# Packed early tables, moved low-rank products and a new order of the first attention in a two-layer language-model tower

## The diff under test

The early tables come in packed form: projection and fusion weights in one transfer, embedding and fusion weights in another, the identity, the norm's parameters and the index column in a third, all low-rank factors in a fourth. The table of ones is filled on the chip. The low-rank products 2, 3 and 4 are issued one step later among the norm's steps. The warming products at the start are 8, and 4 more after the first product. The variance is taken with 64 columns of ones and not with one. Orders of the first attention are new on all engines, and its rounding ends with chunk 4; chunk 5 is done in the norm behind it, chunks 6 and 7 in the quantised feed-forward, whose TensorE waits at first for six chunks alone. The addition of beta on GpSimd comes after the second power, and the attention waits for it only where it adds to the residual.

```diff
-FILLERS = 10
+FILLERS, WAITING = 8, 4
+VAR_COLS = 64
...
-                mm = pe.matmul(self.spread_ps[:, t:t + 1], self.s.sq[:, k, t * P:(t + 1) * P], self.s.c["ones"][:, 0:1],
+                mm = pe.matmul(self.spread_ps[:, t * VAR_COLS:(t + 1) * VAR_COLS], self.s.sq[:, k, t * P:(t + 1) * P], self.s.c["ones"][:, 0:VAR_COLS],
...
         norm.square(act)
+        if beside_act is not None:
+            beside_act(act)
...
-        project(0, 0); project(1, 0); lora_product(0); scores(0, 0); project(0, 1); project_v(); project(1, 1); turn_probs(0)
-        scores(1, 0); turn_probs(1); turn_probs(2); lora_product(1); turn_probs(3); scores(1, 1); turn_probs(4); turn_probs(5)
-        turn_probs(6); values(0, 0); turn_probs(7); turn_probs(8); spread_sums(0); turn_probs(9); values(1, 0); turn_probs(10)
+        project(0, 0); project(1, 0); lora_product(0); scores(0, 0); project_v(); project(0, 1); project(1, 1); scores(1, 0)
+        turn_probs(0); turn_probs(1); lora_product(1); scores(1, 1); turn_probs(2); turn_probs(3); turn_probs(4); turn_probs(5)
+        turn_probs(6); values(0, 0); turn_probs(7); turn_probs(8); turn_probs(9); values(1, 0); spread_sums(0); turn_probs(10)
         turn_probs(11); spread_sums(1); values(1, 1); project_out(0); project_out(1)
...
-        keep_qk(0, 0); keep_qk(1, 0); exps(0, 0); exps(0, 1); keep_qk(0, 1); keep_v(); exps(0, 2); keep_qk(1, 1); exps(0, 3)
-        keep_probs_t(0); magnitude(0); exps(1, 0); keep_probs_t(1); magnitude(1); keep_probs_t(2); keep_probs_t(3); exps(1, 1)
-        keep_probs_t(4); keep_probs_t(5); magnitude(2); exps(1, 2); keep_probs_t(6); keep_out(0); keep_probs_t(7); exps(1, 3)
-        keep_probs_t(8); keep_probs_t(9); magnitude(3); keep_probs_t(10); keep_probs_t(11); magnitude(4); magnitude(5)
-        keep_out(1); magnitude(6); magnitude(7)
+        keep_qk(0, 0); keep_qk(1, 0); exps(0, 0); exps(0, 1); keep_v(); keep_qk(0, 1); exps(0, 2); magnitude(0); exps(0, 3)
+        keep_probs_t(0); keep_probs_t(1); keep_qk(1, 1); exps(1, 0); magnitude(1); exps(1, 1); keep_probs_t(2); keep_probs_t(3)
+        magnitude(2); keep_probs_t(4); exps(1, 2); keep_probs_t(5); keep_out(0); keep_probs_t(6); keep_probs_t(7); exps(1, 3)
+        keep_probs_t(8); keep_probs_t(9); magnitude(3); keep_probs_t(10); keep_probs_t(11); magnitude(4); keep_out(1)
+        magnitude(5); magnitude(6)
...
-        lora_v(); lora_sum(0); maxima(0, 0); maxima(0, 1); maxima(0, 2); scales(0); maxima(0, 3); scales(1); maxima(1, 0)
-        maxima(1, 1); scales(2); levels(0); lora_sum(1); maxima(1, 2); invert(0); levels(1); maxima(1, 3); scales(3); divide(0)
-        invert(1); levels(2); levels(3); levels(4); divide(1); levels(5); attend(0); attend(1)
+        lora_v(); lora_sum(0); maxima(0, 0); maxima(0, 1); scales(0); maxima(0, 2); maxima(0, 3); scales(1); maxima(1, 0)
+        maxima(1, 1); levels(0); scales(2); levels(1); maxima(1, 2); scales(3); maxima(1, 3); invert(0); lora_sum(1); levels(2)
+        invert(1); divide(0); levels(3); divide(1); levels(4); attend(0); attend(1)
...
-        scaling(0); scaling(1); scaling(2); unscale(0); scaling(3); unscale(1); unscale(2); unscale(3); unscale(4); unscale(5)
+        scaling(0); scaling(1); unscale(0); scaling(2); unscale(1); scaling(3); unscale(2); unscale(3); unscale(4)
...
-        sp.dma_start(iota[:, :], dram["iota"]).then_inc(got_ids, 16)
...
-        act.dma_start(fus_proj[:, :, :], fus[:, KD:2 * KD, :]).then_inc(got_proj, 16)
-        act.dma_start(proj_t[:, :, :], dram["proj_t"]).then_inc(got_proj, 16)
-        act.dma_start(fus_emb[:, :, :], fus[:, 0:KD, :]).then_inc(got_emb, 16)
-        act.dma_start(emb_t[:, :, :], dram["emb_t"]).then_inc(got_emb, 16)
+        act.dma_start(proj_tables[:, :], dram["proj_tables"]).then_inc(got_proj, 16)
+        act.dma_start(emb_tables[:, :], dram["emb_tables"]).then_inc(got_emb, 16)
...
+        dve.memset(norms.c["ones"][:, :], 1.0 / D).then_inc(filled, 1)
...
-        dve.wait_ge(got_ids, 32)
-        dve.tensor_scalar(features[:, :], ids[:, :], iota[:, :], None, ALU.is_equal).then_inc(one_hot, 1)
+        dve.wait_ge(got_ids, 16)
+        dve.wait_ge(consts_ready[0][0], consts_ready[0][1])
+        dve.tensor_scalar(features[:, :], ids[:, :], iota[0:ROWS, :], None, ALU.is_equal).then_inc(one_hot, 1)
...
         mm.then_inc(proj_full, 1)
-        pe.wait_ge(got_emb, 32)
+        keep_warm(pe, warm_ps, norms.c["full"], norms.c["full"][:, :], WAITING)
+        pe.wait_ge(got_emb, 16)
...
         first.spread(pe)
-        lora.products(pe, [2])
         pe.wait_ge(norms.scaled, KD * (first.use + 1))
         second.mean(pe)
+        lora.products(pe, [2])
+        second.variance(pe)
         lora.products(pe, [3])
-        second.variance(pe)
+        second.spread(pe)
         lora.products(pe, [4])
-        second.spread(pe)
...
-        begin(pe, weights_ready)
+        pe.wait_ge(weights.quantised, weights.chunks_of(2 * QFT * D))
         for f in range(n_up):
             turn_weights(f)
...
+        begin(pe, weights.done)
         for f in range(n_up, len(fills)):
             turn_weights(f)
...
         quantise_x(1)
+        weights.levels(dve, 2)
         multiply(0)
...
-        if i in (0, 1):
+        if i == 0:
             quantiser.levels(dve, 1)
...
-        quantiser.unscaling(pool, 2)
+        quantiser.unscaling(pool, 3)
```

More of the change, by code:

```diff
@@ L251, in affine, with layer_norm @@
                            scale=self.gamma[:, k:k + 1]).then_inc(self.s.normed, 1)
-def layer_norm(nc, name, after, norms, src, dst, gamma=None, beta=None, beside_dve=None, warming=(0, 0, 0), twice=False):
+def layer_norm(nc, name, after, norms, src, dst, gamma=None, beta=None, beside_dve=None, beside_act=None, warming=(0, 0, 0),
+               twice=False):
     ph = Stage(nc, name)
@@ L292, in layer_norm, with first_attention @@
     return ph.free()
-def first_attention(nc, name, after, src, res, w_qk, w_v, w_out, ident, mask, scale, lora, quantiser):
+def first_attention(nc, name, after, src, res, w_qk, w_v, w_out, ident, mask, scale, lora, quantiser, res_ready):
     ph = Stage(nc, name)
@@ L504, in attend @@
         def attend(t):
+            begin(dve, res_ready)
             dve.wait_ge(out_full, t + 1)
@@ L1307, in tokens_normed @@
     masked = ph.sb("masked", [ROWS, S + 2])
-    emb_t, pca_t = ph.sb("emb_t", [P, KD, ROWS]), ph.sb("pca_t", [PROJ + 1, ROWS])
-    proj_t, fus_emb, fus_proj = ph.sb("proj_t", [P, KD, PROJ]), ph.sb("fus_emb", [P, KD, D]), ph.sb("fus_proj", [P, KD, D])
+    proj_cols, emb_cols = KD * (PROJ + D), KD * (ROWS + D)
+    proj_tables, emb_tables, pca_t = ph.sb("proj_tables", [P, proj_cols]), ph.sb("emb_tables", [P, emb_cols]), ph.sb("pca_t", [PROJ + 1, ROWS])
+    proj_t, fus_proj = (proj_tables[:, lo:hi].rearrange("p (k n) -> p k n", k=KD) for lo, hi in ((0, KD * PROJ), (KD * PROJ, proj_cols)))
+    emb_t, fus_emb = (emb_tables[:, lo:hi].rearrange("p (k n) -> p k n", k=KD) for lo, hi in ((0, KD * ROWS), (KD * ROWS, emb_cols)))
     projected, table, row_sum = ph.sb("projected", [PROJ + 1, D]), ph.sb("table", [ROWS, D]), ph.sb("row_sum", [ROWS, 1])
@@ L1327, in _ @@
     def _(sp):
-        sp.dma_start(mask_i[:, :], dram["mask"].unsqueeze(0).broadcast_to([ROWS, S])).then_inc(got_mask, 16)
+        sp.dma_start(mask_i[low, :], dram["mask"].unsqueeze(0).broadcast_to([V, S])).then_inc(got_mask, 16)
         sp.dma_start(ids[:, :], dram["x"].unsqueeze(0).broadcast_to([ROWS, S])).then_inc(got_ids, 16)
-        sp.dma_start(iota[:, :], dram["iota"]).then_inc(got_ids, 16)
         for sem, pieces in early:
@@ L1368, in _ @@
         first.power(pool)
+        second.power(pool)
         pool.wait_ge(norms.centred, KD * (second.mean_use + 1))
@@ L1371, in _ @@
             pool.tensor_scalar(tokens(h, k), tokens(h, k), beta[:, k:k + 1], None, ALU.add).then_inc(restored, 1)
-        second.power(pool)
     @ph.vector
@@ L1382, in _ @@
         dve.wait_ge(got_mask, 16)
-        dve.tensor_copy(mask[:, 1:S + 1], mask_i[:, :]).then_inc(masks, 1)
-        dve.wait_ge(got_ids, 32)
-        dve.tensor_scalar(features[:, :], ids[:, :], iota[:, :], None, ALU.is_equal).then_inc(one_hot, 1)
+        dve.tensor_copy(mask[low, 1:S + 1], mask_i[low, :]).then_inc(masks, 1)
+        dve.wait_ge(got_ids, 16)
+        dve.wait_ge(consts_ready[0][0], consts_ready[0][1])
+        dve.tensor_scalar(features[:, :], ids[:, :], iota[0:ROWS, :], None, ALU.is_equal).then_inc(one_hot, 1)
         dve.wait_ge(masks, 1)
@@ L1414, in _ @@
         second.keep_variance(dve)
-        lora.sums(dve, [2])
+        lora.sums(dve, [2, 3])
         second.scale(dve)
-        lora.sums(dve, [3])
     @ph.tensor
@@ L1423, in _ @@
         keep_warm(pe, warm_ps, norms.c["full"], norms.c["full"][:, :], FILLERS)
-        pe.wait_ge(got_proj, 32)
+        pe.wait_ge(got_proj, 16)
         for k in range(KD):
@@ L1438, in _ @@
```

(63 more changed lines are left out.)

27 lines of the change are left out of this document (11 added, 16 removed).

## What the kernel has to compute

```python
h = tok(x, mask)                                        # 256 tokens, D = 256
h = h + lora_attention(layernorm(h), ...)               # 16 heads of 16, causal, rank 16
h = h + fp4_linear(silu(gate(xn)) * up(xn), w_down)     # weights rounded to FP4 by blocks of 16
h = h + attention(layernorm(h), ...)                    # 16 heads of 64
for i in range(6):
    x = attn_layer(shift_tokens(x), ...) + x            # local attention, 16 heads of 64, window 64
    x = ffn_layer(shift_tokens(x), ...) + x

def tok(ids, mask):
    combined = [emb[ids], windowed_mean(pca_lookup[ids]) @ proj_w + proj_b]
    fused = combined @ fus_w + fus_b
    return (fused - mean) * rsqrt(var + 1e-5) * ln_g + ln_b

def lora_linear(x, w, a, b):
    return x @ w.T + (x @ a.T @ b.T) / 16

def fp4_quant_dequant(x):                               # blocks of 16 along the last axis
    scale = maximum(max(abs(xb)) / 6, 1e-12)
    return nearest_of([0, .5, 1, 1.5, 2, 3, 4, 6])(abs(xb) / scale) * sign(xb) * scale
```

## Baseline

| what | us |
|---|---|
| median of three runs | 583.55 |
| profiled execution, slowest core's time | 585.81 |
| its span | 584.0 |
| spans of the eight cores | 576.1 to 584.0 |
| TensorE busy | 548.3 |
| VectorE busy | 371.9 |
| ScalarE busy | 316.6 |
| GpSimd busy | 176.3 |

### Profiler output for the unedited kernel

How to read it: one execution, slowest core, us unless ns; L and a number is a source line. 1 busy time by engine, 2 the same in 40 slices (tenths; PEclk the granted TensorE clock), 3 DMA queues, 4 the chain that set the end, 5 groups by cost and what they waited for, 6 DMA issues and landing times.

```text
span 584.0 us, 11996 instructions; the slowest of 8 cores (576.1 to 584.0 us)
## 1 busy us (share of the span) xinstructions
PE 548.3 (94%) x4374; PEld 412.2 (71%) x4374; DVE 371.9 (64%) x1236; ACT 316.6 (54%) x957; POOL 176.3 (30%) x208
## 2 busy tenths in 40 slices
PE   6988959888999789999999999999999999999997
PEld 3576746675566445897579856986699658975796
DVE  4219975543655369835984589448963798269833
ACT  1109723212555326952796368834884379527962
POOL 1013431001000057213741356115810572147300
PEclk7559879999999899999999999999999999999999
DMA  7960000003300031260418040724063223404100
GB/s 198 352 201 2 1 1 0 2 0 143 146 2 0 1 132 51 82 235 1 155 27 290 20 155 19 240 79 154 20 216 102 82 91 122 187 12 146 34 2 19
DMA packets 17310, 54.38 MB, mean 93 GB/s; under 512 B 10923, under 2 KB 12724, under 8 KB 14692
## 3 DMA queue, kind: packets, MB, share of 16 engines
q1 hardware_dynamic: 16385, 53.00, 27.3%
q10 hardware_dynamic: 867, 0.61, 0.4%
HBM read 50.20 MB, written 0.26 MB: 86 GB/s over the span
## 4 chain that ended last, share of the span: by engine, by line
PE 85%; DVE 9%; issue 2%; DMA 1%; ACT 1%; POOL 1%; ACTq 0%; DVEq 0%; POOLq 0%
PE lay_proj_ps L843 5%; PE lay_proj_ps L855 5%; PE lay_turn_ps L970 5%; PE lay_val_ps L916 4%; PE lay_score_ps L882 4%; PE lay_turn_ps L866 4%; PE lay_pt_ps L896 4%; PE lay_proj_ps L929 4%; PE lay_acc_ps L929 4%; PE lay_acc_ps L843 4%; PE lay_score_ps L843 3%; PE lay_proj_ps L970 3%; PE lay_acc_ps L978 3%; PE lay_proj_ps L978 3%; PE lay_pt_ps L855 2%; PE lay_score_ps L970 2%
## 5 line engine op out<-in xcount | busy, mean ns | idle before, releaser
L1233 POOL TENSOR_TENSOR lay_rnorm<-lay_rnorm,expo 128x8 f32<-128x8 f32 x48 | 86.0, 1792 | 4.0
L1036 ACT ACTIVATE lay_probs<-lay_probs,lay_neg_max 128x128 f32<-128x128 f32 x192 | 74.4, 395 | 1.7 <-DVE lay_neg_max L1108 1.7
L1108 DVE CUSTOM_DVE_ANT_0 lay_probs<-lay_score_ps,local_mask,lay_rnorm 128x128 f32<-128x128 f32 x192 | 54.8, 347 | 5.3 <-PE lay_score_ps L882 5.3
L1237 POOL TENSOR_TENSOR lay_qk<-lay_qk,lay_rnorm 128x256 f32<-128x256 f32 x48 | 32.6, 680 | 54.3 <-DVE lay_qk L1154 53.1
L1132 DVE TENSOR_REDUCE lay_ssq<-lay_sq 128x8 f32<-128x512 f32 x48 | 32.7, 680 | 17.7 <-ACT lay_sq L1019 17.7
L231 POOL TENSOR_TENSOR tower_norm_rstd<-tower_norm_var,expo 128x2 f32<-128x2 f32 x5 | 4.0, 804 | 129.5 <-DVE tower_norm_var L226 83.7
L1247 POOL TENSOR_TENSOR lay_rstd<-lay_var,expo 128x1 f32<-128x1 f32 x12 | 6.6, 552 | 103.4 <-DVE lay_var L1169 103.4
L1036 ACT ACTIVATION_READ_ACCUMULATOR lay_probs<-lay_probs,lay_neg_max 128x1 f32 x192 | 37.3, 194 | 0.0
L1116 DVE TENSOR_TENSOR lay_probs<-lay_probs,lay_inv_sum 128x512 f32<-128x512 f32 x48 | 33.8, 704 | 1.6
L866 PEld LDWEIGHTS lay_turn_ps<-ident,lay_qk 128*128 128x128 f32 x192 | 22.6, 141 | 16.9 <-issue 13.4
L843 PE MATMUL lay_proj_ps<-att,xr 128*128 128x512 f32 x72 | 33.9, 593 | 0.0
(11 more groups left out here) (285 smaller groups left out, 1335.1 us busy)
## 6 DMA issues: line engine op xcount, KB each, us to landing
att<-in_w SPq DMA_DIRECT2D x5, 3072.0 KB, 11.9
w_ff<-in_w_ff SPq DMA_DIRECT2D x6, 2176.0 KB, 7.6
att<-in_w SPq DMA_DIRECT2D x5, 1024.0 KB, 5.5
tower_l<-in_l_w SPq DMA_DIRECT2D x1, 4096.0 KB, 24.4
att<-in_w SPq DMA_DIRECT2D x1, 4096.0 KB, 14.0
lay_v_shift<-lay_v_sb SPq DMA_DIRECT2D x24, 128.0 KB, 2.3
tower_raw<-in_w_quant SPq DMA_DIRECT2D x1, 2240.0 KB, 21.4
tower_spare<-in_l_w SPq DMA_DIRECT2D x1, 1792.0 KB, 10.3
```

The lines of the kernel that those rows point to most:

```text
L1036: act.activation(probs[:, b % SLOTS, u, j, :], probs[:, b % SLOTS, u, j, :], ACT.Exp, bias=neg_max[:, b % SLOTS, u, j:j + 1], scale=-1.0, ...
L1108: dve.tensor_tensor_reduce(probs[:, b % SLOTS, u, j, :], score_ps[:, j, u * P:(u + 1) * P], mask[:, t, :], rnorm[:, g, t, head:head + 1], ...
L1233: pool.tensor_tensor(rnorm[:, g, t, :], rnorm[:, g, t, :], expo[:, :], ALU.pow).then_inc(rnorm_ready.sem, 1)
```

## Forecast, written ahead of the run

It took the start, the first attention and its norm to count, with VectorE limiting the attention and all later work moving up unchanged. 1.5 + 0.7 + 1.5 + 4.0 + 0.5 = 8.2 us, from 583.55 to 575.4 us, range 567 to 581.

## On the chip

The edit saved 1.1% of the run time.

The kernel after took 577.4 us (median of 4 executions, 576.27 to 578.09) against 584.35 us for the kernel before in the same comparison (4 executions, 583.04 to 586.09): a ratio of 0.9885, 95% interval 0.986 to 0.9909. The prediction had 575.4 us, range 567 to 581.

What follows compares the result with a forecast made beforehand.

Steps and rivals of the forecast that it cites:

- two chunks fewer ahead of the second division bring the attention's end about 4.0 us forward: Attention's end: two of three rounding chunks ahead of the second division move, 1.7 + 0.7 us each: about 4 us.
- the way to a slower kernel: Attention: exponentials wait behind rounding, VectorE and GpSimd stretch each other, norm's chunk late, clock falls: near 587 us; slower 0.05.
- one chunk of GpSimd's fewer behind the norm gives 0.5 us: After the norm: TensorE waited 2.35 us for GpSimd's two last chunks; only one stays, 0.5 us gained.
- the packed tables bring the table product 1.5 us forward: Start: the packed table is issued about 1 us earlier with less queued ahead of it, saving 1.5 us.
- low-rank products moved behind the steps that they held up give 0.7 us: Start: one product moved behind the mean saves 1.1 us, the one behind the last spread returns 0.4: 0.7 us.
- 1.5 us from the clock in the start: Start: shorter idle time and the 64-column variance could keep or regain TensorE's full clock; only 1.5 us counted.

## Looking back

### Why the prediction was right in sum and wrong in its terms

The forecast was 575.4 us, a gain of 8.2; the kernel took 577.4 us against 584.35, a gain of 6.95.

The main cause of the measured gain is the order of the work at the end of the first attention. In the kernel before, three chunks of the FP4 rounding stood on VectorE between the second inversion and the second division, and GpSimd's multiplications ran beside them and stretched them; the division came 6.2 us after the last value product, and with the change it comes 0.7 us after it. With the attention's part of the change alone, the stretch from the first scores to the first turned weight fell from 46.6 to 40.2 us (mean of the cores; 40.65 in a second try), as much as with the whole change (40.3). With the three chunks moved away and the old order kept, the division stayed 6.35 us behind the product; with the new order and the chunks kept, it came 0.70 us behind it. So the order is what moved it.

- **Step: two chunks fewer ahead of the second division bring the attention's end about 4.0 us forward.** Right in its mechanism, mis-sized in two opposite ways. The end gained 6.8 us: 5.5 us up to the division, and 1.2 us behind it, where the last projection, 3.79 us on the profiled core, fell to 1.95 because TensorE no longer idled 4.95 us ahead of it and kept its full clock. The prediction priced the two chunks at 1.7 + 0.7 us each, which adds up to 4.8 us, and counted about 4 without a reason; on the timeline they fill 5.0 us. It overlooked that chunk 2 ahead of them was stretched too (2.10 and 1.56 us), which gave the other 0.5 us, and it put the clock given back at nothing. On the other side the new order costs 1.2 us in the front, part of what the prediction had named as the way to a slower kernel: VectorE now takes the fourth scaling (2.3 us) ahead of the last row maxima and no longer behind them. That this is the reason was read from the timelines and not tried alone. Net 5.5 us where 4.0 stood.
- **What the 5.5 us up to the division are.** With GpSimd's multiplication cut to 16 columns for three chunks in the kernel before, 2.6 of the 6.2 us vanished: so much was VectorE held up by GpSimd. The rest is the work of the two chunks, 1.5 us each when nothing holds them up (0.78 + 0.74). In the kernel after, on six of the eight cores, it is a division, with one input in PSUM, and not a rounding step, that begins beside GpSimd's multiplication, and it isn't stretched. Core 2:

```profile
67.80 1.15 POOL L1543 TENSOR_TENSOR tower_raw<-att 128x560 f32<-128x560 f32 x1 [1.45 <-DVE att L1566]
67.80 0.63 DVE L506 TENSOR_TENSOR attn_out_t<-attn_out,attn_acc_ps 128x512 f32<-128x512 f32 x1
68.37 1.17 DVE L1565 SCALAR_TENSOR_TENSOR att<-att 128x560 f32<-128x560 f32 x1
```

The division began together with GpSimd's multiplication and took 0.63 us; the rounding step behind it began 0.57 us later, GpSimd still being at work, and took 1.17 us for the 0.73 alone. The second division took 0.69 us beside the next one (71.13 us, GpSimd from 70.40 to 71.54). The Trainium skill, in "SBUF — State Buffer", section "Who interferes with whom", says that a VectorE instruction with two SBUF inputs contends with a GpSimd one that reads SBUF, while one with at most one SBUF input, outside the two-port modes, does not. The trace agrees: the rounding step has two SBUF inputs and took 1.71 us beside GpSimd's 1.14 us and 0.78 us beside its 0.21 us.

- **Step: one chunk of GpSimd's fewer behind the norm gives 0.5 us.** Right; it was 0.7 us. Moving the three chunks out with all orders kept gave the same 0.8 us and nothing else, while the new orders without moving them gave 2.9 us of the 6.2 us between the scores and the weights. The two parts need each other: as soon as the division is early, a chunk left behind it stands ahead of the additions to the residual (5.5 us from division to last addition, 3.7 without it).
- **Step: the packed tables bring the table product 1.5 us forward.** Wrong in sign for the mean core. TensorE's first product with the embedding table began at 8.55 us, in the profile of before at 9.20 and in five other profiles with the old start at 8.35 to 8.54 (mean of the cores), so it hardly moved, and it was no longer what the stage waited for. The index column, which VectorE compares the token ids with, was packed with the identity into a transfer of 66.5 KB, and VectorE's features, which need it, began at 9.10 us for 6.95; the table product follows 5.42 or 5.43 us behind them on every core. It came at 14.5 us for 13.2 (11.9 to 12.3 in the five others). With the index column in a transfer of its own again it came at 13.55 us; the 1.0 us between is not clear of the scatter, so the packing of this column is at most a part of the loss, and the rest stays open. The prediction followed the one chain on the profiled core, where the embedding table landed last. On four other cores of the same execution the product already followed the features by 5.42 or 5.43 us.
- **Step: low-rank products moved behind the steps that they held up give 0.7 us.** Seen, and a little less: on a core at half clock the stretch from the table product to the attention fell from 20.47 to 19.95 us. The mean of the cores gained nothing (19.95 both), because three cores of before (18.57 to 19.61 us) had the full clock for a part of the stretch, and on all cores of after it was down to 0.50 when the table product began.
- **Step: 1.5 us from the clock in the start.** It didn't come. On the two profiled cores TensorE kept its full clock to about 13 us and not 8, and the embedding products took 1.28 us for 1.96 (mean of the cores 1.10 for 1.59), but that time went into the wait for the features (2.70 us of idle time on the profiled core); from 15 to 35 us the clock was 0.50 as before, with the 64-column variance too.

So the sum came near the measured gain partly by luck. The start was to give 3.7 us (1.5 + 0.7 + 1.5) and cost the mean core 1.3; the attention and the norm were to give 4.5 and gave 6.2. For the mean core of the two profiles the gain is 5.1 us (579.6 to 574.5). The other part of the 6.95 us is that the cores lie closer together: the slowest was 4.4 us above the mean in the profile of before and 3.0 to 5.2 us in five more executions of it, and 1.1 to 2.4 us in the four of the kernel after. The timelines show two things behind this. The table product follows the features by 5.42 to 7.86 us in the cores of before, where on four of them TensorE's products behind the embedding table hold it, and by 5.42 or 5.43 in all of after; and the stretch from there to the first projection is 18.57 to 20.47 us in before and 19.94 to 19.96 in after. The prediction counted from one core and had no term for how far the cores lie apart.

### What to carry to other kernels

Where one engine has both its share of the critical stage and fillers for the next one, ask of each filler which wait ends behind it, and put the critical operation first; then move out the fillers that now stand ahead of the next critical operation, as neither step pays in full without the other. If an operation of GpSimd starts together with a VectorE one on operands in SBUF, price the VectorE one with most of GpSimd's time added (here 1.0 of 1.14 us), and let an operation that reads PSUM meet it instead. Before packing small tables into one transfer, look up the first reader of each: a column that is needed early then waits for the whole pack (here VectorE idled 5.4 us ahead of it on the profiled core, 4.0 in the kernel before). And look up which chain binds on all cores, not on the slowest alone.

### What the runs showed of the hardware that was not expected

- VectorE's fp32 rounding step on 560 columns takes 0.73 to 0.78 us alone and 1.71 us when GpSimd's multiplication of 1.14 us starts 0.02 or 0.03 us ahead of it: nearly the sum of both.
- TensorE stayed at 0.50 of its clock while busy in 23.7 of 25.4 us with one column in the variance products, and in 19.1 of 20.0 us with 64.
- The same program starts unevenly: in one execution of the kernel before, the features begin at 5.90 us on one core and at 7.84 us on another, in one of after at 7.79 and 10.90 us. It isn't evened out before the weights: the first turned tile comes at 83.2 to 90.0 us in the one and at 79.9 to 83.3 us in the other.
